# Message-passing layer: normalised node rows gathered from a DRAM table, and the edge loop's centring and scaling rearranged

## The edit

All nodes are loaded and normalised at the start, in four pieces (VectorE statistics; ScalarE one activation for each of 100 tiles of 128 nodes), and stored to a DRAM table `h_tab` (before the relu). Groups 0 to 7 gather raw rows and are normalised in the loop as before; from group 8 on the gather reads `h_tab`, and the relu falls into ScalarE's copy of the turned rows. GpSimd's loop is unrolled, its indices come straight from `src_tab`, and it has four slots, released by TensorE's transposes. VectorE no longer copies indices. The message's `cen` is only centred (in the iteration of its statistics, still eight activations) and the one-hot carries 1/std. The per-iteration node work and the addition of `bo_all` are smaller operations on ScalarE and VectorE in the loop; zeroing `node_in` is a DMA. Loops over iterations have bodies of four.

```diff
+    h_tab = nc.dram_tensor("h_tab", [N, H], f32).ap()
-        rows = sb("rows", [P, 2, 2, TILES, H])
-        raw = sb("raw", [P, 2, TILES, H])
+        hrow = sb("hrow", [P, SLOTS, TILES, H])
+        arow = sb("arow", [P, 2, TILES, H])
 @@ sync
+            load_nat(0, src, s_nats)
+            load_x(0)
+            load_x(1)
+            first_attr(0)
+            load_nat(1, dst, s_natd)
+            load_x(2)
...
             load_attr(2, 0)
+            store_h(0)
             load_attr(3, 1)
+            store_h(1)
...
 @@ gpsimd
+            def gather(g, table, rows_of, indices):
+                for j, n in enumerate(rows_of):
                     pool.indirect_dma_start(
-                        out=raw[:, k, j, :], out_offset=None, in_=x,
-                        in_offset=bass.IndirectOffsetOnAxis(ap=idx[:, k, j:j + 1], axis=0)).then_inc(s_gath[k], 16)
+                        out=hrow[0:n, g % SLOTS, j, :], out_offset=None, in_=table,
+                        in_offset=bass.IndirectOffsetOnAxis(ap=indices(j)[0:n, :], axis=0)).then_inc(s_hg[g % SLOTS], 16)
+            for g in range(GROUPS):
...
+                if g == 2:
+                    pool.wait_ge(s_tabc, TABK)
+                if g == RAWS:
+                    pool.wait_ge(s_tabst, 16 * len(XPIECES))
+                if g >= SLOTS:
+                    pool.wait_ge(s_tra, g - SLOTS + 1)
+                gather(g, x if g < RAWS else h_tab, rows_of, lambda j: src_tab[:, g * CPG + j // 2, j % 2:j % 2 + 1])
...
-            for q in range(PAIRS):
-                xq = xn[:, q * TILES:(q + 1) * TILES, :]
-                pool.tensor_tensor(xq, xq, bo_all[:, :].unsqueeze(1).to_broadcast([P, TILES, H]), ALU.add).then_inc(s_xhb, 1)
 @@ scalar
+            def node_piece(p, t0, t1):
+                act.wait_ge(s_tstat, p + 1)
+                for t in range(t0, t1):
+                    last = act.activation(hn[:, t, :], xn[:, t, :], ACT.Identity, scale=trstd[:, t:t + 1], bias=tshift[:, t:t + 1])
...
-                    act.activation(xT[:, 0:n], ps_ta[:, 0:n], ACT.Copy).then_inc(s_xa, 1)
-                if late:
-                    act.wait_ge(s_rd, i - 1)
-                    (eight activations: cen of group i-2, scale=rstd, bias=shift)
+                    act.activation(xT[:, 0:n], ps_ta[:, 0:n], ACT.Relu).then_inc(s_xa, 1)
+                if nodes is not None:
+                    act.activation(hs[:, 1 - k, :, :], hn[:, bass.ds(nodes * NPT, NPT), :], ACT.Relu).then_inc(s_hs, 1)
                 (h0 of group i, then the square root)
+                if mid:
+                    act.wait_ge(s_mean, i)
+                    for q in range(2 * chunks_in(i - 1)):
+                        last = act.activation(cen[:, 1 - k, q, 0:H - 1], ps_t2[1 - k][:, q * H:(q + 1) * H - 1], ACT.Identity,
+                                              bias=shift[:, 1 - k, q:q + 1])
+                    last.then_inc(s_cen, 1)
                 (copy of the turned attributes of group i+1, then h1 of group i)
 @@ vector, in each iteration
-                    (bn_stats, subtract and max/mult of the eight gathered tiles, copy of idx)
+                    (the same three, but subtract/mult in one, in the iterations of groups 0 to 7 only)
-                        last = nc.vector.tensor_scalar(onehot[...], iota[:, :], dst_tab[...], None, ALU.is_equal)
+                        last = nc.vector.tensor_scalar(onehot[...], iota[:, :], dst_tab[...],
+                                                       rstd[:, k, OUT_T + q:OUT_T + q + 1], ALU.is_equal, ALU.mult)
                     (now after 1/std; before, ahead of the mean)
+                if nodes is not None:
+                    dve.wait_ge(s_xs, nodes * 2 + 1)
+                    nc.vector.tensor_tensor(xb, xb, bo_all[:, :].unsqueeze(1).to_broadcast([P, NPT, H]), ALU.add).then_inc(s_xs, 1)
 @@ tensor
+                        pe.wait_ge(s_hg[s], gathered)   # was s_norm in every iteration
```

More of the change, by code:

```diff
@@ L42, in gnn_layer @@
     WIN = 64
+    SLOTS = 4
     GROUPS = 2 * -(-E // (2 * GROUP))
     FULL = E // GROUP
-    assert FULL == GROUPS - 1 and E % 2 == 0 and GROUPS >= 6
+    assert FULL == GROUPS - 1 and E % 2 == 0
     CHUNKS = GROUPS * CPG
@@ L56, in gnn_layer @@
     PARTS = 2 * NBE
-    T0 = 4
-    assert GROUPS > PARTS + 9
+    RAWS = 8
+    I0 = RAWS + 1
+    I1 = I0 + PARTS
+    assert PARTS % SLOTS == 0 and (GROUPS - 3 - I1) % SLOTS == 0 and GROUPS - 3 > I1
     PAD = -float(1 << 22)
@@ L154, in gnn_layer @@
         s_w, s_base = sem("s_w"), sem("s_base")
-        s_x = sem("s_x")
+        s_x = [sem(f"s_x{p}") for p in range(len(XPIECES))]
         s_const = sem("s_const")
@@ L171, in gnn_layer @@
         s_flag = sem("s_flag")
-        s_free = [sem("s_free0"), sem("s_free1")]
-        s_gath = [sem("s_gath0"), sem("s_gath1")]
+        s_hg = [sem(f"s_hg{k}") for k in range(SLOTS)]
         s_norm = sem("s_norm")
@@ L215, in node_tail, with tiles @@
             return t[(NBLK - 1) * NODES:N, :].rearrange("(p t) d -> p (t d)", t=HALF)
+        def tiles(p):
+            return XPIECES[p][0] * HALF, XPIECES[p][1] * HALF
         block = ctx.enter_context(nc.Block())
@@ L261, in _, with load_nat @@
                              src[g * GROUP:(g + 1) * GROUP].rearrange("(c p t) -> p c t", p=P, t=2)).then_inc(s_ix[g], 16)
[L263 to L267, removed]
+            def load_nat(k, a, landed):
+                full = E // (P * CHUNK)
+                rest = (E - full * P * CHUNK) // CHUNK
+                left = E - (full * P + rest) * CHUNK
                 if full:
@@ L277, in _, with first_attr, load_attr, load_x @@
                                  a[E - left:E].rearrange("(p e) -> p e", p=1)).then_inc(landed, 16)
-            for g in range(2):
-                sp.dma_start(rows[:, g, 1, :, :].rearrange("p (c t) d -> p c (t d)", t=2),
+            def first_attr(g):
+                sp.dma_start(arow[:, g, :, :].rearrange("p (c t) d -> p c (t d)", t=2),
                              attr_rows(g * GROUP, CPG, P)).then_inc(s_attr[g], 16)
-            sp.wait_ge(s_zero, 1)
+            def load_attr(g, k):
+                sp.wait_ge(s_trb, g - 1)
+                sp.dma_start(arow[:, k, :, :].rearrange("p (c t) d -> p c (t d)", t=2),
+                             attr_rows(g * GROUP, CPG, P)).then_inc(s_attr[k], 16)
+            def load_x(p):
+                b0, b1 = XPIECES[p]
+                sp.dma_start(xn[:, b0 * HALF:b1 * HALF, :].rearrange("p (b t) d -> p b (t d)", t=HALF),
+                             node_rows(x, b0, b1)).then_inc(s_x[p], 16)
+            def store_h(p):
+                b0, b1 = XPIECES[p]
+                sp.wait_ge(s_hn, p + 1)
+                if p + 1 < len(XPIECES):
+                    sp.dma_start(node_rows(h_tab, b0, b1),
+                                 hn[:, b0 * HALF:b1 * HALF, :].rearrange("p (b t) d -> p b (t d)", t=HALF)).then_inc(s_tabst, 16)
+                else:
+                    sp.dma_start(node_tail(h_tab), hn[0:LASTP, b0 * HALF:(b0 + 1) * HALF, :].rearrange("p t d -> p (t d)")
+                                 ).then_inc(s_tabst, 16)
+            sp.wait_ge(s_natm, 2)
+            load_nat(0, src, s_nats)
[4 more added lines that the diff above has]
+            load_x(2)
+            sp.wait_ge(s_zero, 2)
+            sp.dma_start(xn[0:LASTP, (NBLK - 1) * HALF:NBLK * HALF, :].rearrange("p t d -> p (t d)"),
+                         node_tail(x)).then_inc(s_x[-1], 16)
             with nc.allow_non_contiguous_dma("one value of each chunk"):
@@ L286, in _ @@
                              dst.rearrange("(o e) -> o e", o=1)[:, 0:(REALC - 1) * CHUNK + 1:CHUNK]).then_inc(s_base, 16)
[L288 to L301, removed]
+            first_attr(1)
+            sp.dma_start(node_in[0:H, 0:NBE * NODES].rearrange("d (b n) -> d b n", n=NODES),
+                         zeros[:, :].unsqueeze(1).to_broadcast([H, NBE, NODES])).then_inc(s_zeroa, 16)
+            sp.dma_start(node_in[0:H, NBE * NODES:AGGW], zeros[:, 0:WIN]).then_inc(s_zeroa, 16)
             load_attr(2, 0)
-            load_x(XPIECES[1:3])
+            store_h(0)
             load_attr(3, 1)
[L305 to L309, removed]
+            store_h(1)
+            load_attr(4, 0)
+            store_h(2)
+            load_attr(5, 1)
+            store_h(3)
+            with sp.Fori(6, GROUPS - 2, 2) as g:
                 load_attr(g, 0)
@@ L420, in _, with tables, node_root, edge_iter @@
             act.dma_start(w[:, :], packed).then_inc(s_w, 16)
[L422 to L437, removed]
+            def tables(k):
+                for q in range(TABK):
+                    n = k * TABK + q
+                    act.wait_ge(s_tabp, n + 1)
+                    tab = (src_tab, dst_tab)[k]
+                    b0, b1 = 2 * q, min(2 * q + 2, CBLK)
+                    act.activation(tab[:, b0 * P:b1 * P, :].rearrange("p (b c) t -> p b t c", c=P),
```

(189 more changed lines are left out.)

251 lines of the change are left out of this document (104 added, 147 removed).

## The computation

```python
h   = relu(layernorm(x))
msg = mlp1(concat([h[src], edge_attr]))     # three 64-wide relu layers, a layernorm, a linear layer
agg = segment_sum(msg, dst, 12500)
out = x + (h + mlp2(concat([h, agg, u])))   # the same kind of MLP on the nodes
```

## Baseline

| | before |
|---|---|
| time, median of 3 runs (lowest to highest) | 2130.61 us (2130.19 to 2131.24) |
| profiled execution: its time / its span | 2127.82 us / 2125.9 us |
| mean granted TensorE clock, of full speed | 0.892 |
| busy share: PE / DVE / ACT / POOL | 73% / 83% / 56% / 71% |

### One profiled run, no edit

One profiled execution on the slowest core, in us unless ns is written; L12 is line 12 of the kernel. 1 busy time (PEld: TensorE's weight loads), 2 busy tenths in 40 slices (PEclk: granted clock), 3 DMA queues, 4 the chain that ended last, 5 costly groups with the idle time before them and its releaser, 6 DMA issues.

```text
span 2125.9 us, 39945 instructions
## 1 busy us (share of the span) xinstructions
PE 1560.8 (73%) x7556; PEld 872.2 (41%) x7556; DVE 1764.1 (83%) x11507; ACT 1192.5 (56%) x2873; POOL 1519.2 (71%) x1607
## 2 busy tenths in 40 slices
PE   4776777767777777777776777877678777777587
PEld 2443344434434443434443344433344434444344
DVE  6999989989988888788888887888888888888845
ACT  4566666656655555555555555555555555555443
POOL 7777777777777777777777777777777777777602
PEclk8899989999998889898889988899988899988789
DMA  5222222222222222222222222222222222222001
GB/s 149 51 55 51 51 50 55 52 50 51 55 52 51 50 56 51 50 51 53 53 51 50 56 51 50 51 55 51 51 50 51 56 50 51 53 50 54 19 21 41
DMA packets 163368, 111.42 MB, mean 52 GB/s; under 512 B 30384, under 2 KB 138196, under 8 KB 163348
## 3 DMA queue, kind: packets, MB, share of 16 engines
q0 software_dynamic: 50048, 51.35, 12.9%
q1 hardware_dynamic: 113156, 59.23, 9.6%
q10 hardware_dynamic: 144, 0.63, 0.1%
HBM read 107.89 MB, written 3.20 MB: 52 GB/s over the span
## 4 chain that ended last, share of the span: by engine, by line
POOL 45%; issue 22%; DVE 22%; PE 5%; DMA 3%; DVEq 1%; ACT 0%; POOLq 0%; ACTq 0%
POOL raw L376 45%; DVE onehot L636 4%; DVE rows L657 4%; DVE bn L628 3%; DVE bn L618 3%; DMA raw<-in_x_dram,idx 3%; DVE rows L691 3%; DVE node_in L610 1%; PE l L958 1%; PE l L965 1%; DVEq L601 1%; PE l L970 1%; PE tb L981 1%; PE ta L981 1%; DVE idx L650 1%
## 5 line engine op out<-in xcount | busy, mean ns | idle before, releaser
L376 POOL DMA_INDIRECT raw<-in_x_dram,idx x1564 | 1484.5, 949 | 502.5 <-issue 482.5
L618 DVE BATCH_NORM_STATS2 bn<-raw 128x6 f32<-128x64 f32 x1564 | 217.3, 212 | 264.2 <-DMA raw<-in_x_dram,idx 258.4
L862 PE MATMUL l<-h,w 128*128 128x512 f32 x392 | 229.9, 670 | 237.4 <-ACT h L474 235.9
L867 PE MATMUL ta<-ident,rows 128*128 128x128 f32 x782 | 162.6, 343 | 246.0 <-DVE rows L691 245.9
L636 DVE TENSOR_SCALAR onehot<-iota,dst_tab 128x64 f32<-128x64 f32 x1564 | 298.4, 296 | 0.0
L691 DVE TENSOR_SCALAR rows<-rows,rstd 128x64 f32<-128x64 f32 x1564 | 293.2, 275 | 0.1
L657 DVE TENSOR_SCALAR rows<-raw,st 128x64 f32<-128x64 f32 x1564 | 283.1, 283 | 0.0
L877 PE MATMUL l<-xT,w 128*128 128x512 f32 x392 | 273.5, 790 | 0.0
L867 PEld LDWEIGHTS ta<-ident,rows 128*128 128x128 f32 x782 | 102.9, 168 | 415.6 <-DVE rows L691 415.4
L443 ACT ACTIVATE h<-l,w 128x512 f32<-128x512 f32 x196 | 134.5, 686 | 247.6 <-PE l L862 247.6
L447 ACT ACTIVATE xT<-ta 128x512 f32<-128x512 f32 x196 | 116.8, 596 | 272.0 <-PE ta L867 271.9
(11 more groups left out here) (145 smaller groups left out, 1957.3 us busy)
## 6 DMA issues: line engine op xcount, KB each, us to landing
rows<-in_edge_attr_dram SPq DMA_DIRECT2D x195, 256.0 KB
raw<-in_x_dram,idx POOLq DMA_INDIRECT x1564
xn<-in_x_dram SPq DMA_DIRECT2D x6, 512.0 KB
out_dram<-res SPq DMA_DIRECT2D x12, 256.0 KB, 2.1
nat<-in_src_dram SPq DMA_DIRECT2D x1, 768.0 KB
nat<-in_dst_dram SPq DMA_DIRECT2D x1, 768.0 KB
w<-in_weights_dram ACTq DMA_DIRECT2D x1, 614.0 KB, 4.0
rows<-in_edge_attr_dram SPq DMA_DIRECT2D x1, 64.0 KB
```

The lines of the kernel that those rows point to most:

```text
L376: pool.indirect_dma_start(out=raw[:, k, j, :], out_offset=None, in_=x, in_offset=bass.IndirectOffsetOnAxis(ap=idx[:, k, j:j + 1], axis=0)) ...
L618: last = nc.vector.bn_stats(bn[:, RAW_T + q, :], raw[:, j, q, :])
L862: pe.matmul(ps_l2[:, 0:m], wl2[:, :], h1[:, 0:m], start=True, stop=True).then_inc(s_l2, 1)
L867: last = pe.transpose(ps_ta[:, c * P:(c + 1) * P], rows[:, k, 0, 2 * c:2 * c + 2, :].rearrange("p t d -> p (t d)"), ident[:, :])
```

## On the chip

Faster: a run takes 2.2% less time than it did.

| | before | after |
|---|---|---|
| time, median | 2130.4 us | 2083.93 us (2081.01 to 2085.84) |
| span of the profiled execution | 2125.9 us | 2082.3 us |
| last gather ends | 1990.3 us | 1980.7 us |
| from there to the end of the span | 135.6 us | 101.6 us |

The ratio is 0.9781, 95% interval [0.9764, 0.9798]: 46 us faster. The forecast was 2099 us in a range of 2080 to 2145. The ends in the table are those of one profiled execution of each kernel; the one before took 2127.8 us, 2.6 us under its median.

The account below looks back on a forecast made before the run. The prediction took GpSimd's gathers, not VectorE, to bound the edge loop. Its terms summed as 2130.6 - 18 - 24.6 + 12 = 2100 us; likeliest 2099 us, range 2080 to 2145.

Parts of the forecast that it names:

- The floor of 10 us for a group: GpSimd's edge loop: gathers with their issue take 1.26 us each, 10 us for eight, and the change keeps this.
- The 18.0 us of slot waits leave the path: GpSimd's gather stream: its waits for VectorE to release slots, 18.0 us, were to disappear from the time.
- Most of the VectorE work that disappears was hidden behind the gathers: Edge loop: most VectorE work the change removes ran behind GpSimd's gathers, so removing it gains no time; no size given.
- The end, forecast 24.6 us shorter: From the last whole group's landing (1986.85 us) to its turning (2011.43 us): about 24.6 us were to go.
- The table's cost at the start, charged 12 us: Start: 100 node tiles on ScalarE, some 31 us; four slots hide about 20 us, and 12 us were charged.
- The ring of 9.5 us: Loop's dependent stages per group, third layer to h1: 9.5 us, or 9.8 with square root, within the 10 us allowed.
- Centring: Loop stage now between h0 and h1, charged 2.46 us per group.
- The sum: Whole kernel: 2130.6 us less 18 for slot waits, less 24.6 at the end, plus 12 at the start: 2100 us.

## Afterwards

### Why the prediction was right, and where it was not

**The main cause.** The kernel is bound by 1564 gathers of 1.25 us each. It became 46 us faster mainly for two reasons, and neither needs the DRAM table. First, GpSimd no longer works on 13 additions just when VectorE has the last groups to finish: 18 us. Second, GpSimd's gather stream no longer stops 13 times for about 2 us: 22.6 us, and with that 4.8 us of waiting at the very end of the program went. The pauses stand in both kernels whose gathers are issued in a loop with copied indices, and in none of the eight that issue them unrolled with indices straight from `src_tab`. The number of slots is not the reason: they are gone with two slots too. Which half of that edit removes them, and why they are there, was not tried. The kernel before with only three parts of the change (additions of `bo_all` done by VectorE in the loop, four row slots with unrolled gathers, one normalising pass instead of two) took 2085.1 us against the change's 2083.9: its last gather ends 22.2 us earlier than before and its end is 22.5 us shorter.

**The floor of 10 us for a group: right.** Gathers cost about 0.945 us and 0.30 us of issue before and after, from the table, and 0.948 us when the changed kernel read all rows from `x`.

**"The 18.0 us of slot waits leave the path": the step that failed.** GpSimd did not wait 18 us for slots. 52 of the 54 gaps booked to VectorE were the ordinary 0.30 us that every gather has, before and after; over that, slots cost 1.6 us. What left the gathers' path were the 13 pauses, 22.6 us, which were part of the 482.5 us booked as issue and which the prediction took for the floor. That this number lies near 18 is luck.

**"Most of the VectorE work that disappears was hidden behind the gathers": right for the kernel before, but only just.** With 52 additions of 0.29 us put into the iterations with node work, slot waits appeared and the last gather ended 12 us later. With four slots on top, that stretch ran at 1.32 us a gather, since VectorE now paused 3.5 us at each turn of its loop of four iterations; the two profiled executions with and without the second normalising pass have their last gather at 1996.5 and 1968.1 us (by the median times the pass is worth 24 us). With the single pass and two slots the kernel took 2126.9 us: two slots do not take up VectorE's pause of 4.1 to 4.4 us at each turn, four do. I had expected waits in each group, because the dropped pass had freed slots early; the waits come once in four groups, so that reason is not shown.

**The end, forecast 24.6 us shorter: right in kind, too small.** It became 34.0 us shorter (135.6 to 101.6 us from the last gather's end). The additions' part is shown from both sides: taking them off GpSimd in the kernel before shortened the end by 18.0 us, putting them back into the change lengthened it by 18.3. The forecast had read one stretch only, from landing to turning. It left out that the iterations behind it also become shorter (turning to node stage 22.1 us, before 26.6), and 4.8 us between the last output and the end of the span.

**The table's cost at the start, charged 12 us: about right.** The slot waits at the start are 17.5 us over ordinary gaps; against the kernel with those three parts alone the change's last gather ends 12.6 us later (1980.7 against 1968.1), and with ScalarE's node activations cut to copies the change took 9 us less, 2074.6 us. At the end the table gives about as much back: the change that makes the table but reads raw rows has an end 9.0 us longer, the kernel with the three parts one 11.5 us longer.

**The ring of 9.5 us "fits, barely": right in its result.** The loop ran at the gathers' pace and TensorE waited for gathers. Centring took 1.73 us where 2.46 were charged. How near the limit is showed when the change normalised raw rows behind the one-hots: TensorE waited 410 us for them and the kernel took 2440.7 us, at a granted clock of 0.81 of full speed. With the same pass ahead of the one-hots it took 2085.3, at 0.90.

**The sum.** Gathers: forecast 6 us earlier (18 less 12), measured 9.6, of which the gaps give 22.6 for the pauses, less 15.9 more of slot waits (17.5 against 1.6), and 3.1 for shorter gathers (9.8 together). End: forecast 24.6, measured 34.0. Together 43.6 of span against 30.6.

Not tried: the unrolled gathers alone, the three parts without moving the additions, and 1/std in the one-hot alone. The kernel with the three parts does without the last and takes the change's time.

### What to carry to other kernels

A wait that is booked to an engine is not yet time lost: list the gaps of the limiting engine one by one, and compare each with the gap that every such instruction has. Look for rare long gaps too, which a sum booked as issue hides, and for their rhythm: a regular one can belong to a loop and not to the work. After the last transfer, look for what the transferring engine does next, and whether another engine's operation lasts exactly as long. Before paying for a table, try the smaller edits (unrolled issue, slots, one pass, order in the stream) alone.

### What the runs showed of the hardware

- While GpSimd runs 13 additions with no gap (15.9 us), one VectorE operation that is under way as they begin ends only with the last: 16.5 us for a one-hot (median 0.245), 16.1 us for a subtraction of 128x8. The Trainium skill, "SBUF — State Buffer", section "SBUF: two separate sides", says that the two engines share a port pair by an exclusive lock: in the cases that it lists, whichever operation starts first has the pair for its whole instruction, and the other is blocked. The trace agrees that one engine is blocked, but it is VectorE, whose operation is recorded as starting 0.2 us before the additions (1983.49 against 1983.69 us with the additions put back), and for thirteen instructions in a row. That the lock is the cause was not tried.
- A ScalarE activation of 128x63 has a median of 421 ns with scale and bias from memory, and 328 ns with the bias alone. The Trainium skill, "ScalarE: Activation LUTs", section "What ACT_TABLE_LOAD costs", gives about 93 ns for each such operand; the trace agrees (93). On VectorE an operation of 128x64 has a median of 249 ns with one such operand (247 where it also does two steps of arithmetic) and 308 ns with two.
- Before, SyncE waits 4.9 us for TensorE's sequencer at the very end of the program, and 5.0 us with the additions moved alone; with unrolled gathers it was 0.2 us. Why was not tried.
- With the gathers in a loop of 16, GpSimd paused for 1.9 to 2.4 us every 142 to 145 us, 13 times, in the kernel before and in the one with the additions moved alone; with unrolled gathers it did not. VectorE paused at the head of its loop in the iterations with node work, for 0.83 us with bodies of two iterations and 3.3 to 4.4 us with bodies of four. Both are booked as issue, and their cause is open.
